# Second layer's chunk output built transposed, four column groups of TensorE, in a fused transformer kernel

**Profiler page.** The page is one execution under the profiler, slowest core; times in us unless marked ns, Lnnn a source line. Parts: engine busy times, 40 slices in busy tenths (PEclk is TensorE's granted clock), DMA queues, the critical chain, the costliest instruction groups (busy, mean ns, idle before and its releaser), DMA issues.

```text
span 688.8 us, 13702 instructions
## 1 busy us (share of the span) xinstructions
PE 662.7 (96%) x4309; PEld 594.3 (86%) x4309; DVE 521.9 (76%) x1301; ACT 384.1 (56%) x845; POOL 191.2 (28%) x307
## 2 busy tenths in 40 slices
PE   7988999999999999999999999999999797999997
PEld 4867798889889898988898898989897777999996
DVE  5889678777787867786777777677867988577773
ACT  4766637655683667376546755683767563133222
POOL 3212304201330232033113302320252472243213
PEclk9999999999999999999999999999999899999999
DMA  9400100010010001000100010100042029557330
GB/s 301 165 17 23 45 0 17 24 43 1 30 44 6 0 30 49 0 15 23 42 0 15 23 42 0 30 20 0 0 129 64 1 91 184 94 185 106 63 62 16
DMA packets 40277, 34.44 MB, mean 50 GB/s; under 512 B 5011, under 2 KB 38963, under 8 KB 40115
## 3 DMA queue, kind: packets, MB, share of 16 engines
q1 hardware_dynamic: 40242, 34.02, 19.5%
HBM read 24.04 MB, written 9.96 MB: 49 GB/s over the span
## 4 chain that ended last, share of the span: by engine, by line
PE 77%; DVE 11%; issue 5%; ACT 5%; POOL 1%; DMA 1%; DVEq 0%; SPq 0%; ACTq 0%
PE gp L1526 10%; PE gp L1528 9%; PE gp L1527 9%; PE tp L1532 9%; PE sc L1584 4%; PE sc L1586 4%; PE sc L1583 4%; PE sc L1894 4%; PE gp L1532 3%; PE sc L1528 3%; PE sc L1527 3%; PE sc L1526 3%; PE sc L1647 2%; PE tp L1659 2%; DVE sc L1201 2%
## 5 line engine op out<-in xcount | busy, mean ns | idle before, releaser
L726 POOL TENSOR_SCALAR prob<-prob,rinv 128x1024 f32<-128x1024 f32 (+7 forms) x128 | 96.3, 755 | 218.9 <-DVE rinv L1206 218.9
L898 ACT ACTIVATE prob<-sc,nmax 128x1024 f32<-128x1024 f32 (+7 forms) x128 | 95.5, 746 | 82.0 <-DVE nmax L1201 81.9
L1532 PE MATMUL tp<-ident,prob 128*128 128x128 f32 x576 | 86.1, 276 | 2.3 <-DVE pT1l L1214 1.5
L1532 PEld LDWEIGHTS tp<-ident,prob 128*128 128x128 f32 x576 | 66.9, 140 | 16.8 <-DVE pT1l L1214 7.2
L1201 DVE CUSTOM_DVE_ANT_1 sc<-sc,mask 128x1024 f32<-128x1024 f32 (+1 forms) x64 | 65.9, 1030 | 17.3 <-PE sc L1586 16.8
L1214 DVE TENSOR_TENSOR pT1l<-tp,pT1h 128x512 fp32r<-128x512 f32 (+3 forms) x128 | 69.2, 582 | 2.9 <-ACT pT1h L907 2.0
L907 ACT ACTIVATE pT1h<-tp 128x512 fp32r<-128x512 f32 (+3 forms) x128 | 59.6, 521 | 15.0 <-PE tp L1532 15.0
L1526 PE MATMUL gp<-pT1h,vh 128*128 128x512 f32 (+2 forms) x128 | 49.0, 383 | 0.0
L1527 PE MATMUL gp<-pT1l,vh 128*128 128x512 f32 (+2 forms) x128 | 46.0, 359 | 0.0
L1528 PE MATMUL gp<-pT1h,vl 128*128 128x512 f32 (+2 forms) x128 | 45.9, 359 | 0.0
L907 ACT ACTIVATE pT0h<-tp 128x512 fp32r<-128x512 f32 (+1 forms) x64 | 27.4, 438 | 25.1 <-PE tp L1532 23.3
(11 more groups left out here) (539 smaller groups left out, 2060.7 us busy)
## 6 DMA issues: line engine op xcount, KB each, us to landing
qk_scratch<-stagh SPq DMA_DIRECT2D x16, 256.0 KB, 3.1
st_q<-qk_scratch SPq DMA_DIRECT2D x16, 192.0 KB, 5.2
st_k<-qk_scratch SPq DMA_DIRECT2D x16, 192.0 KB, 5.1
raw_k<-in_L_attn_W_K_dram SPq DMA_DIRECT2D x8, 256.0 KB, 2.8
raw_q<-in_L_attn_W_Q_dram SPq DMA_DIRECT2D x8, 256.0 KB, 2.7
raw_v<-in_L_attn_W_V_dram SPq DMA_DIRECT2D x8, 256.0 KB, 3.1
raw_q<-in_L_attn_W_O_dram SPq DMA_DIRECT2D x8, 256.0 KB, 2.6
qk_scratch<-stagl SPq DMA_DIRECT2D x8, 256.0 KB, 3.3
```

Of the source, the lines that this page charges most:

```text
L726: nc.gpsimd.tensor_scalar(prob[s % 4][:, 0:w], prob[s % 4][:, 0:w], rinv[:, s % 4:s % 4 + 1], 1.0, ALU.mult, ALU.mult).then_inc(pn_done, 1)
L898: nc.scalar.activation(prob_view(prob[s % 4], TILE[s]), score_view(sc[s % 2], TILE[s]), ACT.Exp, scale=-1.0, bias=nmax[:, s % 4:s % 4 + 1] ...
L1532: last = nc.tensor.transpose(g[:, k * P:(k + 1) * P], b, idn)
```

**Old kernel.**

| | before |
|---|---|
| time, median of 3 | 690.49 us (690.41 to 690.53) |
| profiled execution: its time, its span | 690.53 us, 688.8 us |
| TensorE (PE) busy | 662.7 us, 96% of the span |
| VectorE (DVE) busy | 521.9 us, 76% |
| ScalarE (ACT) busy | 384.1 us, 56% |
| GpSimd (POOL) busy | 191.2 us, 28% |
| chain that ended last | PE 77%, DVE 11%, issue 5%, ACT 5%, POOL 1%, DMA 1% |
| line 1894, the products of OC | 4% of that chain |

**Computes.**

```
def _L1_attn_ref(x, qkv_w, qkv_norm_w, proj_w, proj_norm_w, norm_w, s):
    ...
    def step(S, qkv_c):
        qi, ki, vi = qkv_c
        scores = einsum('bhtd,bhsd,hts->bhts', qi, ki, mask)
        intra = einsum('bhts,bhsd->bhtd', scores, vi)
        cross = einsum('bhtd,ht,bhde->bhte', qi, lam_t, S)
        o = scale * (intra + cross)
        kv = einsum('bhtd,ht,bhte->bhde', ki, lam_rev, vi)
        return (lam_T * S + kv, o)
    ...
    out = _rmsnorm(out, norm_w, 1e-06)                      # x * rsqrt(mean(x*x) + eps) * w
    out = _rmsnorm(out, proj_norm_w, eps) @ _weight_quant(proj_w).T
```

**Patch.** OC is made transposed, output columns on the partitions and tokens along the free axis. A head's values, in a block of 32 columns in which the other head of its pair has zeros, are now stationary, and the masked scores move. Each of the four pairs of a half writes 32 partitions through a column group of its own (`tile_position`). The state term is turned round in the same way. The product of the two norm weights is applied as ScalarE and VectorE split the bank into the high and the low part, so the step OT and GpSimd's multiplication are gone. ScalarE squares the bank once, and a new step NS multiplies the squares by two columns (ones, and the squared first weight) to get both sums by token; VectorE scales them. The norm weights are loaded as four columns instead of two broadcast rows.

```diff
-        v_wide = m.take("v_wide", [P, H1, P])
+        v_wide = m.take("v_wide", [P, H1, 2 * D1])
...
-                names = [moe[0], moe[1], oc, st, kv, at0, at1, late_[0], late_[1], moe[2], ot, late_[2], late_[3], s0, s1,
+                names = [moe[0], moe[1], oc, st, kv, at0, at1, late_[0], late_[1], moe[2], ns, late_[2], late_[3], s0, s1,
                          moe[3], s2, s3, dn, po]
             else:
-                names = [s0, s1, s2, s3, oc, st, kv, at0, at1, f"OC_{r}", ot, dn, po, f"OT_{r}", f"PO_{r}"]
+                names = [s0, s1, s2, s3, oc, st, kv, at0, at1, f"OC_{r}", ns, dn, po, f"NS_{r}", f"PO_{r}"]
...
+            pool.wait_ge(norms_in, 16 * 4)
+            link(nc.gpsimd.tensor_tensor(colw[:, 10:12], colw[:, 2:4], colw[:, 4:6], ALU.mult))
...
-                nc.gpsimd.tensor_tensor(o2[:], o1[:], projw[:], ALU.mult).then_inc(o2_done, 1)
 
             def norm_factor(i):
-                pool.wait_ge(y_step, i + 1)
+                pool.wait_ge(r_dve, r1.read(f"NS_{i}"))
...
-                elif name[:2] == "OC":
-                    act.wait_ge(r_dve, r1.read(name))
-                    last = nc.scalar.activation(y_square[:, 0, :], src[:, 0:D], ACT.Square, scale=scale_y[:, i:i + 1],
-                                                accum_out=y_sums[:, i, 0:1])
                 else:
-                    last = nc.scalar.activation(yT[0][:], src[:, 0:D].rearrange("p (a b) -> p a b", b=P), ACT.Copy)
+                    nc.scalar.activation(o_square[:, i % 2, :, :], src[:, 0:D].rearrange("p (a b) -> p a b", b=P),
+                                         ACT.Square).then_inc(y_square, 1)
+                    for b in range(2):
+                        last = nc.scalar.activation(yT[i % 2][0][:, b, :], src[:, b * P:(b + 1) * P], ACT.Copy,
+                                                    scale=colw[:, 10 + b:11 + b])
...
-            def square_sum(i):
-                nc.scalar.activation(y_square[:, 1, :], o1[:], ACT.Square, scale=float(D) ** -0.5,
-                                     accum_out=y_sums[:, i, 1:2]).then_inc(y_step, 1)
...
                 elif name[:2] == "OC":
-                    ins = nc.vector.scalar_tensor_tensor(out=o1[:], in0=src[:, 0:D], scalar=scale_o[:, i:i + 1], in1=normw[:],
-                                                         op0=ALU.mult, op1=ALU.mult)
+                    hi, lo = yT[i % 2]
+                    for b in range(2):
+                        ins = minus(hi[:, b, :], lo[:, b, :], src[:, b * P:(b + 1) * P], colw[:, 10 + b:11 + b])
...
-                elif name[:2] == "OT":
-                    ins = minus(yT[0][:], yT[1][:], src[:, 0:D].rearrange("p (a b) -> p a b", b=P))
+                elif name[:2] == "NS":
+                    ins = nc.vector.tensor_scalar(y_sums[:, i, :], src[:, 0:2], scale_y[:, i:i + 1], scale_y[:, i:i + 1],
+                                                  ALU.mult, ALU.mult)
...
-                        mm(g[:, b * P:(b + 1) * P], qdT[:, b, i * P:(i + 1) * P], state[:, b, :], start=(b == 0), stop=False,
+                        mm(g[:, b * P:(b + 1) * P], state[:, b, :], qdT[:, b, i * P:(i + 1) * P], start=(b == 0), stop=False,
                            skip_group_check=True)
-                for hh in range(H1):
-                    b = hh // HALF
-                    last = mm(g[:, b * P:(b + 1) * P], (masked if i < NT - 1 else masked_last)[:, hh, :], v_wide[:, hh, :],
-                              start=(i == 0 and hh == 0), stop=(hh == H1 - 1), skip_group_check=True)
+                scored = masked if i < NT - 1 else masked_last
+                for b in range(2):
+                    for e in range(2):
+                        for j in range(HALF // 2):
+                            hh = b * HALF + 2 * j + e
+                            last = mm(g[2 * D1 * j:2 * D1 * (j + 1), b * P:(b + 1) * P], v_wide[:, hh, :], scored[:, hh, :],
+                                      start=(i == 0 and b == 0 and e == 0), stop=(b == 1 and e == 1), skip_group_check=True,
+                                      tile_position=(0, 2 * D1 * j))
...
+            def norm_sums(name, i):
                 g = free1(name)
-                pe.wait_ge(o2_done, i + 1)
-                transposes(g, [o2[:, k * P:(k + 1) * P] for k in range(KT)], ident[:]).then_inc(r_ready, 1)
+                pe.wait_ge(y_square, i + 1)
+                for b in range(2):
+                    last = mm(g[:, 0:2], o_square[:, i % 2, b, :], sum_w[:, b, :], start=(b == 0), stop=(b == 1))
+                last.then_inc(r_ready, 1)
```

More of the change, by code:

```diff
@@ L203, in transformer_kernel @@
         q_sum = m.take("q_sum", [P, CH])
-        y_square = m.take("y_square", [P, 2, D])
+        o_square = m.take("o_square", [P, 2, 2, P])
         m = Memory(nc, qk_place, qk1_place)
@@ L209, in transformer_kernel @@
         masked = m.take("masked", [P, H1, P])
-        v_wide = m.take("v_wide", [P, H1, P])
+        v_wide = m.take("v_wide", [P, H1, 2 * D1])
         m = Memory(nc, qk1_place, vv_place)
         raw_dn = m.take("raw_dn", [P, 2, G, I])
-        normw = m.take("normw", [P, D])
-        projw = m.take("projw", [P, D])
         hot = m.take("hot", [P, G, E])
@@ L249, in transformer_kernel @@
         silu = [m.take(f"silu{n}", [P, 2, I]) for n in range(2)]
-        o1 = m.take("o1", [P, D])
-        o2 = m.take("o2", [P, D])
-        yT = [m.take(f"yT{n}", [P, KT, P], F32R) for n in "hl"]
+        yT = [[m.take(f"yT{a}{n}", [P, KT, P], F32R) for n in "hl"] for a in range(2)]
         state = m.take("state", [P, 2, P])
@@ L262, in transformer_kernel @@
         small = m.take("small", [P, 16])
+        sum_w = colw[:, 12:16].rearrange("p (b c) -> p b c", c=2)
         m = Memory(nc, xq_place, fc_place)
@@ L317, in transformer_kernel @@
             sem(name) for name in "decay_in decays masks_done prep_done pb_done sel_done".split()]
-        state_done, qk_out, qk_rest_out, qd_done, o2_done, stacks_zero, v_wide_zero, v_wide_done = [
-            sem(name) for name in "state_done qk_out qk_rest_out qd_done o2_done stacks_zero v_wide_zero v_wide_done".split()]
+        state_done, qk_out, qk_rest_out, qd_done, stacks_zero, v_wide_zero, v_wide_done = [
+            sem(name) for name in "state_done qk_out qk_rest_out qd_done stacks_zero v_wide_zero v_wide_done".split()]
         st_in = [sem(f"st_in{n}") for n in range(2)]
-        y_step, y_done = [sem(name) for name in ("y_step", "y_done")]
+        norm_cols, y_square, y_done = [sem(name) for name in ("norm_cols", "y_square", "y_done")]
         XT = [f"XT{k * NCH + c}" for c in range(NCH) for k in range(KT)]
@@ L409, in transformer_kernel @@
         XSTEPS = 11
-        ACT1 = ("WD", "X", "LG", "QA", "KA", "GU", "KV", "AT", "OC", "OT")
-        DVE1 = ("WD", "X", "RT", "QA", "KA", "GU", "KV", "SC", "AT", "OC", "ST", "DN", "OT", "PO")
+        ACT1 = ("WD", "X", "LG", "QA", "KA", "GU", "KV", "AT", "OC")
+        DVE1 = ("WD", "X", "RT", "QA", "KA", "GU", "KV", "SC", "AT", "OC", "ST", "DN", "NS", "PO")
         def projections(c):
@@ L423, in step @@
             at0, at1, dn = [f"{n}_{i - 1}" for n in ("AT0", "AT1", "DN")]
-            oc, st, ot, po = [f"{n}_{r - 1}" if r else None for n in ("OC", "ST", "OT", "PO")]
+            oc, st, ns, po = [f"{n}_{r - 1}" if r else None for n in ("OC", "ST", "NS", "PO")]
             kv, s0, s1, s2, s3 = [f"{n}_{r}" for n in ("KV", "SC0", "SC1", "SC2", "SC3")]
@@ L428, in step @@
             elif i == 2:
-                names = [moe[0], moe[1], "SC0_0", "SC1_0", "SC2_0", "SC3_0", at0, at1, moe[2], oc, st, kv, moe[3], s0, s1, ot, dn,
+                names = [moe[0], moe[1], "SC0_0", "SC1_0", "SC2_0", "SC3_0", at0, at1, moe[2], oc, st, kv, moe[3], s0, s1, ns, dn,
                          s2, s3, po]
             elif i < NT:
-                names = [moe[0], moe[1], oc, st, kv, at0, at1, late_[0], late_[1], moe[2], ot, late_[2], late_[3], s0, s1,
+                names = [moe[0], moe[1], oc, st, kv, at0, at1, late_[0], late_[1], moe[2], ns, late_[2], late_[3], s0, s1,
                          moe[3], s2, s3, dn, po]
             else:
-                names = [s0, s1, s2, s3, oc, st, kv, at0, at1, f"OC_{r}", ot, dn, po, f"OT_{r}", f"PO_{r}"]
+                names = [s0, s1, s2, s3, oc, st, kv, at0, at1, f"OC_{r}", ns, dn, po, f"NS_{r}", f"PO_{r}"]
             return [name for name in names if name]
@@ L524, in own_columns @@
             first_ = t[:, 0, 0:D1]
-            return bass.AP(first_.tensor, first_.offset, [first_.ap[0], [HALF * P, 2], [P + D1, HALF], [1, D1]])
+            return bass.AP(first_.tensor, first_.offset, [first_.ap[0], [4 * D1, HALF], [3 * D1, 2], [1, D1]])
         def as_shape(src, dst):
@@ L624, in _ @@
                              down[bass.ds(e, 1)].rearrange("a (m p) i -> p m a i", p=P)).then_inc(dn_in, 16)
-            sp.dma_start(normw[:], norm_w.partition_broadcast(P)).then_inc(norms_in, 16)
```

(51 more changed lines are left out.)

**Estimate beforehand.** The prediction took TensorE as the limit where the change acts, until VectorE stands in the way. From 690.5 us it took off 14.3 and added 2 (about 1 at the end, 1 for new waits): 678 us, range 668 to 690 us.

**Outcome.** Faster: a run takes 2.4% less time than it did.

The kernel after takes 673.91 us (672.85 to 675.43) against 690.51 us before, a ratio of 0.9757 (95% interval 0.9735 to 0.978). The profiled execution took 674.31 us, its span is 672.4 us.

The account below looks back on a forecast made before the run.

Parts of the forecast that it names:

- The prediction's rival: In the products of scores and values: passes into different column groups run one after the other, nothing saved, about 692 us.
- neighbouring products overlap in pairs, not four at a time: In the products of scores and values: only two neighbouring products overlap at once, a gain of 14.3 us.
- The transposes give way to the sums of squares: nothing: In each tile on TensorE: sums of squares take about as long as the 0.38 us transposes, so no change.
- About 1 us is lost at the end: At the kernel's end: the last norm factor can start only behind the last sums, a loss of about 1 us.
- Shorter tiles bring some new waits, 1 us: Across the tiles: with VectorE busy up to 8 of 10 us, shorter tiles add new waits, 1 us by estimate.

**Why the prediction was right, and what it mis-sized.**

The prediction was 678 us with a range of 668 to 690 us; 673.91 us was measured. The direction and its cause, products in different column groups that overlap, were right. How far they overlap was wrong by 6.2 us, and costs that the sum had too low or left out made up for part of that; that 678 lies so near is in part luck.

**Main cause: four column groups of TensorE work at the same time.** The products of scores and values (the step OC), 32 passes a tile, went from 3.57 to 1.01 us a tile, 8 x 2.56 = 20.5 us in all. With the values widened again to 128 stationary columns and everything else of the change kept, the kernel took 693.77 us against 691.5 us for the kernel before, so without the groups the change saves nothing: its other gain, 2.1 us told below, is less than its costs. The prediction's rival, passes that run one after the other, is out. That passes into different column groups run at the same time, which no row of before showed, is in the trace of the kernel after: four start within the first 0.13 us of OC, 0.006 us apart, where in the kernel before one starts every 0.112 us.

**The step that failed: "neighbouring products overlap in pairs, not four at a time".** Two passes a product are in the rows: the 16 products of an OC are 32 passes in every run. That both go to one group is the program's own, one `tile_position` a product, and a group's passes that run alone follow one another, 0.109 us apart (above). That they hold back the queue behind them was the author's estimate, and it gave 14.3 us where 20.5 us was measured. By it the 16 products would need 17 steps of 0.109 us, about 1.85 us; they need 1.01 us, in eight bursts of four passes. With the four products of a group put in a row OC took 2.39 us and the kernel 684.76 us: even there pairs of passes overlap from the fifth start on. The 4 + 12 + 4 steps fit a next group whose first pass starts as the fifth of the old one's eight does. This is an estimate from the times of the starts, for the trace does not name a pass's group; what lets a pass start ahead of others is not shown. Starts strictly in program order, with one pass of a group at a time, would in that run allow no overlap but that of a group's last pass with the next one's first, 29 steps; 20 were measured, so by this count the order of starts does not hold across column groups here.

**"The transposes give way to the sums of squares: nothing" was wrong by 0.22 us a tile.** The sums (the step NS) take 0.36 us against 0.14 us for the transposes, though only two columns move. Left out of the sum altogether was the passage into the groups and out: the state product grew from 0.44 to 0.54 us and the step behind OC from 0.37 to 0.47 us, and both are back without the groups (0.44 and 0.36 us). That is 0.1 us each way; what takes it is not shown. So a tile gains 2.56 - 0.22 - 0.2 = 2.1 us, which is the 14.00 to 11.90 us measured from one OC to the next.

**"About 1 us is lost at the end" was 2.7 us.** The last OC is 2.56 us shorter, yet the stretch from it to the end went from 11.50 to 11.66 us. With the values widened again, and so the last OC as long as before, that stretch was 14.3 us, 2.8 us more than before the change. The prediction saw that the last norm factor starts later, but not that the sums of the tile before had also slid behind the last OC, and that VectorE takes up the last sums (666.78 us) only after an addition (666.38 us) that waits 1.34 us for the factor before. Two factors of 2.6 us each thus follow one another. Moving the two steps of sums forward brought 671.54 us, 8.9 us from the last OC to the end.

**"Shorter tiles bring some new waits, 1 us" did not come; a wait went instead.** In two stretches after, TensorE was busy for all of 10 us and VectorE for 7.4 and 7.5, no more than the 7.2 and 8.0 before. Ahead of the first OC 2.1 us were gained by accident: the four new small operations of GpSimd put off its 512-column sum by 1.1 us, so that two VectorE products, sel and picked, ran at 0.42 us each and not at 1.48 and 1.37 us. With the small operations moved forward the collision was back, the stretch took 17.39 us as before the change (17.36), and the kernel 676.19 us. What the traces show of it is over three times the duration beside q_sum and qdT, with each VectorE product ending 0.3 us after the GpSimd operation beside it; by what means one holds up the other they do not show.

By stretches: -2.1 ahead of the first OC, -15.6 from first to last OC, +0.2 behind it, and +1.2 in the part before; with these the span goes from 688.8 to 672.4 us. By terms that is -20.5 for OC, +2.9 for the sums and the passages of seven tiles, +2.7 at the end, -2.1 from the collision, +1.2 in the part before, and 0.6 us of gain between the first and the last OC that no term explains. The +1.2 us is likely spread between executions: TensorE's products already lag by 1.6 us at 62 us, long before the first changed load, at 528 us, and at that point the four other kernels that were run with the change lag by 0.65 to 2.44 us. Executions of the kernel before have spans from 688.3 to 691.1 us.

**What to carry to other kernels.**

Products with outputs 32 columns wide that contract over all 128 rows shared TensorE by four column groups here, 1.01 us for what took 3.57 us. Where a kernel has such products, put the narrow operand stationary, let neighbours in the queue go to different groups, and read the gain from start to start. Then look at what stood behind the long step: once it was a third as long, the order of the last small steps set the end here, 11.7 us from the last OC on or 8.9 us. And judge a change by its own stretch: 2.1 us here came from a collision on another pair of engines that the change moved by chance.

**What the hardware showed beyond that.**

- Order decides how much of the overlap comes: 1.01 us with neighbours in different groups, 2.39 us with a group's four products in a row, 3.57 us without groups, for the same 32 passes.
- A float32 product with 128 stationary columns and two moving ones (NS) took 0.09 us a pass (0.36 us for four), nearly as long as a pass over 128 columns in OC, 0.112 us before.
- Before the change TensorE waited 3.4 us for VectorE and then had a granted clock of 0.53 of full speed from 571.4 to 575.0 us; twelve transposes took 2.47 us there. After, it waited 1.4 us, the clock was 1.00 from 570.5 to 573.0 us, and they took 1.47 us. Before, then after, PE busy and its granted clock:

```profile
571.40:575.00 3.60, 3.59 (x19) 0.53 1.27 146
```

```profile
570.50:573.00 2.50, 2.43 (x21) 1.00 0.82 151
```
